# First attention of a two-layer model on one core: latents by batch, values inside the first step, scores ahead of value products, blocks that end without a GpSimd drain

## Chip, cores, metric

One core of a Trainium2 chip runs the whole program in one launch. The metric is device time in microseconds (us), the median of repeated runs. TensorE is called PE (its weight loads PEld), VectorE DVE, ScalarE ACT, GpSimd POOL, SyncE SP.

## What is computed

The reference is a chain of two layers on 2 sequences of 512 tokens and 512 features in float32: latent attention, feed-forward, grouped attention, feed-forward, then low-rank attention, feed-forward, causal attention, feed-forward. Nearly all of the edit is in the first attention, on x after a layer norm:

```
C_q  = x @ Wq_d + bq_d                    # 12 latents a token
C_kv = x @ Wkv_d + bkv_d                  # 4 latents a token, keys and values
q = (C_q @ W_qk + b_qk) as 32 heads of 4
attn = softmax(q . C_kv / sqrt(4))        # 32 heads, 512 x 512 each, per sequence
V = (C_kv @ Wv_u + bv_u) as 32 heads of 16
out = attn @ V
```

## The kernel before

`build` (L3390) runs ten blocks one after the other: loads, layer norm, then each attention with a feed-forward chain behind it. A block is an `nc.Block()` inside a `with ExitStack()`. At its end every engine issues a drain, all meet at a barrier, and `Names.release` (L68) clears the block's semaphores (L70) and runs one more barrier (L71), which have a POOL drain each. The trace books a block's own drains and barrier on the line of its `with`: 1333 is the first attention, 1649 the second, 2856 the fourth (`attn1b_block`), 249 and 599 the feed-forward chains.

`attn0a_block` (L1309) is the first attention. Float32 products are made of three fp32r matmuls on high and low parts (`mm3`, L35).

**Ahead of its steps.** SP loads the weights (L1373 to 1378); one of its loads is `bv`, the value bias repeated on 128 partitions. ACT starts only when all six loads of `s_load` are there (L1400). PE makes four latent tiles (12 matmuls each, L1512): key latents of batch 0 and 1, then query latents of batch 0 and 1. ACT takes each out of PSUM with its bias and then makes high parts of all 1024 tokens (L1409) and a part of the keys (L1410); DVE makes low parts (L1456) and the keys (L1458). Then PE projects values for eight 128-token tiles (L1522), three matmuls of 4 rows a tile, into the two banks that the scores use later, and DVE adds `bv` on the way out (L1462). The query projection of step 0 (L1590) and its first scores (L1594) come behind all that.

**The steps.** There are 16 steps, one for 4 heads and one batch, each cut into 8 groups g. The engines' programs are loops over step and g written out by hand (PE L1594, DVE L1498, ACT L1434); each engine works in that order, and semaphores tie them together.

- *Scores* (`scores`, L1547): two matmuls of 32 rows, for two heads, in the row groups 2a and 2a+1 of the array, with a = g % 2. DVE takes the maximum over the keys (`maximum`, L1471). There are two banks, so scores g wait for maximum g-2.
- *Maxima* (`turn_maxima`, L1540): four transposes; DVE adds them to the queries (`shift`, L1479).
- *Scores by key* (`scores_by_key`, L1560), a step later: 16 matmuls u of 32 rows, in row group u % 4, each followed on ACT by an exponential (`exponential`, L1419). With two banks, matmul u waits for exponential u-2 and, at u = 0, for the shift.
- *Value products* (`times_v`, L1571): four a step, each 8 matmul records that use all 128 rows. *Back to tokens* (`back_to_tokens`, L1583): four transposes of the result, which DVE divides by the sum (`to_tokens`, L1486).
- *Query projection* of the next step (`project_queries`, L1534): three matmuls of 13 rows in row group 0; ACT (`signed_queries`) and DVE (`mix_queries`) finish it.

In group g of step s PE does, in this order: scores (s, g); the two scores by key u = 2g-2 and 2g-1 of the step before (u = 14 and 15 in group 0 of the step after); the transposed maxima at g = 0; value products at g = 0, 2, 4 and 6; the query projection at g = 2; back to tokens at g = 5. Rows of scores (s, g) and of its two scores by key are always in different halves of the array: at even g the scores have row groups 0 and 1, the scores by key 2 and 3, and at odd g the other way round.

POOL clears buffers, adds the output bias to the residual (L1396) and is done by 51 us. In `attn1b_block` POOL has 134 DMAs of its own to issue (128 on L2977 and L2979, 6 on L2958) and ends with the masking of the last scores (L2995).

Of the kernel before, what the change touches and what calls it, by code (L numbers as in the profile page):

```python
# [25 lines left out]
P = 128  # L26
# [47 lines left out]
def load_block(nc, m, d):  # L74
# [3 lines left out]
    with ExitStack() as ctx:  # L78
# [6 lines left out]
        block = ctx.enter_context(nc.Block())  # L85
# [36 lines left out]
def layernorm_block(nc, m, prefix):  # L122

    with ExitStack() as ctx:
# [10 lines left out]
        block = ctx.enter_context(nc.Block())  # L135
# [106 lines left out]
def ffn0_chain(nc, m, d, prefix, project=None):  # L242
# [6 lines left out]
    with ExitStack() as ctx:  # L249
# [31 lines left out]
        block = ctx.enter_context(nc.Block())  # L281
# [305 lines left out]
def ffn1_chain(nc, m, d, prefix, project=False):  # L587
# [11 lines left out]
    with ExitStack() as ctx:  # L599
# [36 lines left out]
        block = ctx.enter_context(nc.Block())  # L636
# [672 lines left out]
def attn0a_block(nc, m, d, prefix):  # L1309
# [4 lines left out]

    QLAT, KVLAT, HD = 12, 4, 16
    ROWS = 3 * KVLAT
# [16 lines left out]
    with ExitStack() as ctx:  # L1333
# [9 lines left out]
        bv, out_bias = n.sb("bv", [P, DIM]), n.sb("out_bias", [P, DIM])  # L1343
# [23 lines left out]
        block = ctx.enter_context(nc.Block())  # L1367
        LOADS = 6
        aux_flat = aux[:, :, :].rearrange("p t q -> p (t q)")

        @block.sync
        def _(sp):
            for dst, name in ((down[:, :, :], "a0_down"), (down_bias[:, :], "a0_down_bias"), (wqk[:, :], "a0_wqk"),  # L1373
                              (wv[32:32 + KVLAT, :], "a0_wv"), (row_kind[:, :], "a0_row_kind")):
# [4 lines left out]
            sp.wait_ge(s_lo, 4)  # L1379
# [3 lines left out]
            sp.wait_ge(s_hi, 5)  # L1383
            sp.wait_ge(s_kmix, 1)
            m.prefetch(sp, 0, m.pre[0][:, :].rearrange("p (k o) -> p k o", k=KT),
                       d["a0_wo"].rearrange("(k p) o -> p k o", p=P))
# [12 lines left out]
        def _(act):  # L1399
# [3 lines left out]
            act.activation(wv_hi[32:32 + KVLAT, :], wv[32:32 + KVLAT, :], ACT.Copy).then_inc(s_hi, 1)  # L1403
            for g in range(4):
# [27 lines left out]

            signed_queries(0)
            for step in range(STEPS + 2):  # L1434
                for g in range(NG):
                    if g == 0 and step >= 2:
                        exponential(step - 2, NU - 2)
                        exponential(step - 2, NU - 1)
                    if g >= 1 and 1 <= step <= STEPS:
                        exponential(step - 1, 2 * g - 2)  # L1440
                        exponential(step - 1, 2 * g - 1)
                    if g == 2 and step >= 2:
                        output(step - 2)
                    if g == 3 and step + 1 < STEPS:
                        signed_queries(step + 1)

        @block.vector
        def _(dve):
            for g, (lo, full, hi) in enumerate(((down_lo[:, :, :], down[:, :, :], down_hi[:, :, :]),
                                                (wqk_lo[:, :], wqk[:, :], wqk_hi[:, :]),  # L1450
                                                (wv_lo[32:32 + KVLAT, :], wv[32:32 + KVLAT, :],
                                                 wv_hi[32:32 + KVLAT, :]))):
                dve.wait_ge(s_hi, g + 1)
                dve.tensor_tensor(lo, full, hi.bitcast(F32), ALU.subtract).then_inc(s_lo, 1)
            dve.wait_ge(s_hi, 4)
            dve.tensor_tensor(lat_lo[:, :], lat[:, 1, :], lat_hi[:, :].bitcast(F32), ALU.subtract).then_inc(s_lo, 1)  # L1456
            dve.wait_ge(s_hi, 5)
            dve.scalar_tensor_tensor(keys[:, :], lat[:, 0, :], row_kind[:, 1:2], key_part[:, :].bitcast(F32),  # L1458
                                     ALU.mult, ALU.add).then_inc(s_kmix, 1)
            for t in range(TILES):  # L1460
                dve.wait_ge(s_vps, t + 1)
                dve.tensor_tensor(values[:, t, :, 0:HD], proj[t % 2].rearrange("p (h x) -> p h x", x=HD),  # L1462
                                  bv[:, :].rearrange("p (h x) -> p h x", x=HD), ALU.add).then_inc(s_v, 1)
# [46 lines left out]
        def _(pe):  # L1510
            pe.wait_ge(s_lo, 1)
            for g in range(4):  # L1512
                if g >= 2:
                    pe.wait_ge(s_latev, g - 1)
                for k in range(KT):
                    last = mm3(pe, proj[g % 2], pair(down_hi, down_lo, slice(None), k, bass.ts(g // 2, P)),
                               pair(m.xnT_hi, m.xnT_lo, slice(None), k, bass.ts(g % 2, SEQ)),
                               start=k == 0, stop=k == KT - 1)
                last.then_inc(s_lat, 1)
            pe.wait_ge(s_lo, 4)  # L1520
            pe.wait_ge(s_latev, 4)
            for t in range(TILES):  # L1522
# [11 lines left out]
            def project_queries(step):  # L1534
                turn, b = divmod(step, BATCH)
                aux_free(("Q", step))
# [10 lines left out]
            def scores(step, g):  # L1547
# [4 lines left out]
                if g == 0:  # L1552
                    pe.wait_ge(s_q, step + 1)
                for e in range(2):
# [5 lines left out]
            def scores_by_key(step, u):  # L1560
# [28 lines left out]

            project_queries(0)  # L1590
# [25 lines left out]
def attn0b_block(nc, m, d, prefix):  # L1616
# [32 lines left out]
    with ExitStack() as ctx:  # L1649
# [46 lines left out]
        block = ctx.enter_context(nc.Block())  # L1696
# [529 lines left out]
def attn1a_block(nc, m, d, prefix):  # L2226
# [40 lines left out]
    with ExitStack() as ctx:  # L2267
# [44 lines left out]
        block = ctx.enter_context(nc.Block())  # L2312
# [515 lines left out]
def attn1b_block(nc, m, d, prefix):  # L2828
# [27 lines left out]
    with ExitStack() as ctx:  # L2856
# [41 lines left out]
        block = ctx.enter_context(nc.Block())  # L2898
# [407 lines left out]
def lay_out_attention(o, a):  # L3306
# [11 lines left out]
    bias[0:12, 1], bias[12, 1], bias[32:36, 1] = a["L0_attn_a_bq_d"], 1.0, a["L0_attn_a_bkv_d"]  # L3318
    o["a0_down_bias"] = bias
# [4 lines left out]
    o["a0_wv"], o["a0_bv"] = a["L0_attn_a_Wv_u"], a["L0_attn_a_bv_u"]  # L3324
# [163 lines left out]
```

## Time and profile before

| | us |
|---|---|
| median of 3 runs (lowest to highest) | 2502.71 (2499.04 to 2507.53) |
| the profiled execution, own time | 2466.62 |
| its span, first to last instruction | 2464.9 |
| busy: PE / DVE / ACT / POOL | 2196.4 / 1449.0 / 1121.2 / 691.5 |
| granted PE clock, mean | 0.955 |
| first attention, 31.4 to 313.4 | 282.0 |

A row of the timeline reads: start, duration, engine, line, operation, output<-inputs, partitions x elements, how many instructions are merged into the row; in brackets how long the engine was idle before it, and what ended that. A matmul's form begins with rows*columns of the array. PE's ends are modelled, so starts are what counts.

### The profile page before, as it was taken

The page shows a single profiled execution, that of the slowest core. Times are in us where ns is not written, and L with a number is a line of the kernel's source. Part 1 is how long each engine was busy: PE and PEld are TensorE (multiplying, and loading weights), DVE is VectorE, ACT ScalarE, POOL GpSimd, SP SyncE. Part 2 cuts the span into 40 slices and gives each one's busy share as a digit, 9 for nine tenths or more (in the row PEclk, how much of TensorE's full clock was granted, in tenths as well). Part 3 has the DMA queues.
Part 4 walks back from the last instruction along what each step waited for, and adds up shares of the span by engine and source line. Part 5 has one row for each costly group of instructions (what it writes and reads, how often), then busy time and mean ns, then how long its engine had stood idle before and what let it go on. Part 6 is the DMA issues. An engine that isn't in the chain of part 4 may idle for free. (4 is left out here: it accounts for less than half of the span.)

```text
span 2464.9 us, 33960 instructions
## 1 busy us (share of the span) xinstructions
PE 2196.4 (89%) x11760; PEld 1516.3 (62%) x11760; DVE 1449.0 (59%) x2655; ACT 1121.2 (45%) x2710; POOL 691.5 (28%) x871
## 2 busy tenths in 40 slices
PE   4899898878999999999987799999999986899978
PEld 3333366756776777777765666766766664555447
DVE  4787665426655655655646455555555555657746
ACT  2467653214444444444434455545555533325543
POOL 2000000545444444444330111111111121346611
PEclk9699999989999999999999899999999987989989
DMA  2000013651111111111001100000000011453400
GB/s 65 25 1 1 1 58 119 151 125 52 31 39 49 34 39 49 34 39 35 14 35 54 44 32 32 1 32 32 32 32 3 18 48 45 149 98 69 78 22 35
DMA packets 93757, 114.07 MB, mean 46 GB/s; under 512 B 36547, under 2 KB 51267, under 8 KB 91414
## 3 DMA queue, kind: packets, MB, share of 16 engines
q1 hardware_dynamic: 45590, 73.63, 9.2%
q0 software_dynamic: 48000, 38.28, 7.0%
q8 instruction: 98, 1.61, 0.3%
q14 instruction: 69, 0.57, 0.1%
HBM read 84.49 MB, written 27.26 MB: 45 GB/s over the span
## 5 line engine op out<-in xcount | busy, mean ns | idle before, releaser
L1811 POOL TENSOR_TENSOR attn0b_probs<-attn0b_probs,attn0b_recip 128x128 f32<-128x128 f32 (+3 forms) x256 | 192.4, 772 | 225.3 <-DVE attn0b_recip L2050 225.2
L2446 ACT ACTIVATE attn1a_probs<-attn1a_scores,attn1a_negmax 128x128 f32<-128x128 f32 (+3 forms) x256 | 132.5, 522 | 175.5 <-DVE attn1a_negmax L2563 175.5
L1917 ACT ACTIVATE attn0b_probs<-attn0b_scores,attn0b_negmax 128x128 f32<-128x128 f32 (+3 forms) x256 | 132.7, 523 | 149.5 <-DVE attn0b_negmax L2043 148.3
L1477 DVE TENSOR_REDUCE attn0a_negmax<-attn0a_by_query 128x2 f32<-128x1024 f32 x128 | 151.3, 1220 | 37.4 <-PE attn0a_by_query L1556 37.3
L1925 ACT ACTIVATE attn0b_probsT<-attn0b_turned 128x128 f32<-128x128 f32 (+3 forms) x128 | 56.0, 437 | 245.1 <-PE attn0b_turned L2191 244.7
L2204 PE MATMUL attn0b_out<-attn0b_probsT,attn0b_v_now 128*128 128x512 f32 x320 | 154.6, 614 | 12.1 <-DVE attn0b_probsT L2057 12.1
L2376 POOL TENSOR_TENSOR attn1a_q_tok<-attn1a_part_a,attn1a_part_b 128x256 f32<-128x256 f32 x64 | 47.0, 734 | 350.0 <-DVE attn1a_part_b L2588 350.0
L2563 DVE TENSOR_REDUCE attn1a_negmax<-attn1a_scores 128x2 f32<-128x256 f32 (+3 forms) x128 | 105.6, 825 | 52.5 <-PE attn1a_scores L2772 50.5
L2043 DVE TENSOR_REDUCE attn0b_negmax<-attn0b_scores 128x2 f32<-128x256 f32 (+3 forms) x128 | 104.8, 819 | 46.2 <-PE attn0b_scores L2180 46.2
L2784 PE MATMUL attn1a_turned<-ident_f,attn1a_probs 128*128 128x128 f32 x640 | 114.2, 276 | 17.9 <-DVE attn1a_probsT L2571 16.1
L37 PE MATMUL attn0b_aux<-attn0b_wo_hi,attn0b_oT_hi 128*128 128x512 f32 x256 | 126.4, 494 | 1.4 <-DVE attn0b_oT_lo L2061 1.4
L1568 PE MATMUL attn0a_by_key<-attn0a_shifted,attn0a_keys 32*128 32x512 f32 x256 | 104.5, 521 | 18.3 <-ACT probsT_odd L1424 9.0
L2191 PE MATMUL attn0b_turned<-ident_f,attn0b_probs 128*128 128x128 f32 x640 | 94.8, 275 | 23.4 <-POOL attn0b_probs L1811 22.0
L2784 PEld LDWEIGHTS attn1a_turned<-ident_f,attn1a_probs 128*128 128x128 f32 x640 | 76.0, 140 | 56.0 <-ACT attn1a_probs L2446 24.3
L2066 DVE TENSOR_TENSOR x_resident<-x_resident,attn0b_aux 128x512 f32<-128x512 f32 x64 | 44.1, 689 | 104.6 <-PE attn0b_aux L39 104.6
L2191 PEld LDWEIGHTS attn0b_turned<-ident_f,attn0b_probs 128*128 128x128 f32 x640 | 75.8, 140 | 48.3 <-POOL attn0b_probs L1811 32.6
L37 PE MATMUL attn0b_aux<-xnT,attn0b_wq_hi 128*128 128x512 f32 x240 | 100.7, 420 | 2.1 <-ACT attn0b_q_raw L1938 2.1
L2176 PE MATMUL attn0b_scores<-attn0b_kT_hi,attn0b_qT_hi 128*128 128x128 f32 (+3 forms) x256 | 91.7, 358 | 10.5 <-DVE attn0b_qT_lo L2037 10.5
L39 PE MATMUL attn0b_aux<-attn0b_wo_lo,attn0b_oT_hi 128*128 128x512 f32 x256 | 100.7, 393 | 0.0
L38 PE MATMUL attn0b_aux<-attn0b_wo_hi,attn0b_oT_lo 128*128 128x512 f32 x256 | 100.5, 393 | 0.0
L1778 POOL TENSOR_TENSOR attn0b_wq_lo<-pre,attn0b_wq_hi 128x512 fp32r<-128x512 f32 x32 | 42.8, 1341 | 189.0 <-ACT attn0b_wq_hi L1876 189.0
L2571 DVE COPY attn1a_probsT<-attn1a_turned 128x128 f32<-128x128 f32 (+3 forms) x128 | 62.5, 489 | 56.6 <-PE attn1a_turned L2784 56.3
(507 smaller groups left out, 6254.8 us busy)
## 6 DMA issues: line engine op xcount, KB each, us to landing
pre<-in_b_o SPq DMA_DIRECT2D x16, 1024.0 KB, 5.5
pre<-in_b_q SPq DMA_DIRECT2D x8, 1024.0 KB, 6.3
pre<-in_b_kv SPq DMA_DIRECT2D x5, 1024.0 KB, 5.2
attn0b_vals<-attn0b_v_out SPq DMA_DIRECT2D x16, 256.0 KB, 4.6
attn0b_keys_hi<-attn0b_part_hi POOLq DMA_DIRECT2D x32, 128.0 KB, 4.8
attn0b_keys_lo<-attn0b_part_lo POOLq DMA_DIRECT2D x32, 128.0 KB, 7.4
attn0b_v_now<-attn0b_vals SPq DMA_DIRECT2D x16, 256.0 KB
attn0b_kT_hi<-attn0b_keys_hi POOLq DMA_DIRECT2D x16, 256.0 KB, 3.2
```

The costliest lines, as they stand in the source:

```text
L37: pe.matmul(out, lhs[0], rhs[0], start=start, stop=False)
L39: return pe.matmul(out, lhs[0], rhs[1], start=False, stop=stop)
L1477: dve.tensor_reduce(into, by_query[g % 2][:, :, :], AX.X, ALU.max, negate=True).then_inc(s_max, 1)
L1568: pe.matmul(by_key[u % 2][:, :], keys[rows, bass.ts(b * QT + kt, P)], shifted[rows, step % 2, :], start=True, stop=True).then_inc(s_by_key, 1)
L1811: pool.tensor_tensor(x, x, recip[:, r % 2, e:e + 1].broadcast_to([P, (qt + 1) * P]), ALU.mult).then_inc(s_scaled, 1)
L1917: act.activation(probs[:, r % 2, e, 0:width], scores[r % 2][:, e, 0:width], ACT.Exp, bias=negmax[:, r % 2, e:e + 1], accum_out=sums[:, r % ...
L2043: dve.tensor_reduce(negmax[:, r % 2, :], scores[r % 2][:, :, 0:(qt + 1) * P], AX.X, ALU.max, negate=True).then_inc(s_max, 1)
L2191: last = pe.transpose(turned[:, e, k, :], probs[:, r % 2, e, bass.ts(k, P)], m.ident[:, :])
L2204: last = pe.matmul(out[:, :, :].rearrange("v g q -> v (g q)"), v_now[:, b, k, :], probsT[:, at % 2, k, :, :].rearrange("p g q -> p (g q)") ...
L2446: act.activation(probs[:, r % 2, e, 0:width], scores[r % 2][:, e, 0:width], ACT.Exp, bias=negmax[:, r % 2, e:e + 1], accum_out=sums[:, h % ...
L2563: dve.tensor_reduce(negmax[:, r % 2, :], scores[r % 2][:, :, 0:(qt + 1) * P], AX.X, ALU.max, negate=True).then_inc(s_max, 1)
L2784: last = pe.transpose(turned[:, k, :], probs[:, r % 2, e, bass.ts(k, P)], m.ident[:, :])
```

## The change

In `attn0a_block`:

- Latent tiles go batch by batch: keys and queries of batch 0, then keys of batch 1, the query projection of step 0, and the queries of batch 1. Splitting into high and low parts and mixing of keys are done per batch, the second half on DVE behind the first maximum of step 0.
- The value bias is a fifth row of the value weights against a row of ones in the latents (row 36). The load of `bv` and the addition on DVE go; ACT copies the values out of PSUM instead.
- The values are projected tile by tile in the eight groups of step 0, into the banks of the scores by key, which are idle then.
- PE's order in a group is now: the two scores by key, the scores of the *next* group, maxima, value products, query projection (at g = 1 instead of 2), a value projection in step 0, back to tokens. ACT makes its part of the next queries at g = 2 instead of 3, ahead of the copy of the output.

In all blocks `nc.Block(no_gpsimd_drain=True)` leaves POOL's drain out of the end of the block; the other engines drain as before, and the barrier is one of semaphores alone. `release` is not touched.

```diff
-        block = ctx.enter_context(nc.Block())
+        block = ctx.enter_context(nc.Block(no_gpsimd_drain=True))
...
+    VROWS = slice(32, 32 + KVLAT + 1)
...
-            sp.dma_start(bv[:, :], d["a0_bv"].partition_broadcast(P)).then_inc(s_load, 16)
...
+            def latents(g):
                 act.wait_ge(s_lat, g + 1)
-                act.activation(lat[:, g // 2, bass.ts(g % 2, SEQ)], proj[g % 2], ACT.Identity,
-                               bias=down_bias[:, g // 2:g // 2 + 1]).then_inc(s_latev, 1)
-            act.wait_ge(s_latev, 4)
-            act.activation(lat_hi[:, :], lat[:, 1, :], ACT.Copy).then_inc(s_hi, 1)
-            act.activation(key_part[:, :], lat[:, 0, :], ACT.Copy, scale=row_kind[:, 0:1]).then_inc(s_hi, 1)
+                act.activation(lat[:, g % 2, bass.ts(g // 2, SEQ)], proj[g % 2], ACT.Identity,
+                               bias=down_bias[:, g % 2:g % 2 + 1]).then_inc(s_latev, 1)
+            def split_latents(b):
+                act.wait_ge(s_latev, 2 * (b + 1))
+                act.activation(lat_hi[:, bass.ts(b, SEQ)], lat[:, 1, bass.ts(b, SEQ)], ACT.Copy).then_inc(s_hi, 1)
+                act.activation(key_part[:, bass.ts(b, SEQ)], lat[:, 0, bass.ts(b, SEQ)], ACT.Copy,
+                               scale=row_kind[:, 0:1]).then_inc(s_hi, 1)
+            def copy_values(t):
+                act.wait_ge(s_vps, t + 1)
+                act.activation(values[:, t, :, 0:HD], by_key[t % 2][:, :].rearrange("p (h x) -> p h x", x=HD),
+                               ACT.Copy).then_inc(s_v, 1)
...
+            latents(0)
+            latents(1)
+            split_latents(0)
+            latents(2)
             signed_queries(0)
+            latents(3)
+            split_latents(1)
             for step in range(STEPS + 2):
                 for g in range(NG):
+                    if step == 0:
+                        copy_values(g)
...
+                    if g == 2 and step + 1 < STEPS:
+                        signed_queries(step + 1)
                     if g == 2 and step >= 2:
                         output(step - 2)
-                    if g == 3 and step + 1 < STEPS:
-                        signed_queries(step + 1)
...
                         maximum(step, g)
+                    if step == 0 and g == 0:
+                        low_latents(1)
+                        mix_keys(1)
...
+            def project_values(t):
+                pe.wait_ge(s_lo, 4 + t // QT)
                 if t >= 2:
                     pe.wait_ge(s_v, t - 1)
-                mm3(pe, proj[t % 2], pair(lat_hi, lat_lo, slice(32, 32 + KVLAT), bass.ts(t, P)),
-                    pair(wv_hi, wv_lo, slice(32, 32 + KVLAT)), start=True, stop=True).then_inc(s_vps, 1)
+                mm3(pe, by_key[t % 2][:, :], pair(lat_hi, lat_lo, VROWS, bass.ts(t, P)),
+                    pair(wv_hi, wv_lo, VROWS), start=True, stop=True).then_inc(s_vps, 1)
...
+                if step == 0 and u == 0:
+                    pe.wait_ge(s_v, TILES)
...
+            latents(0)
+            latents(1)
+            latents(2)
             project_queries(0)
-            pe.wait_ge(s_v, TILES)
-            pe.wait_ge(s_kmix, 1)
+            latents(3)
             pe.wait_ge(s_ones, 3)
+            scores(0, 0)
             for step in range(STEPS + 2):
                 for g in range(NG):
-                    if step < STEPS:
-                        scores(step, g)
                     if g == 0 and step >= 2:
                         scores_by_key(step - 2, NU - 2)
                         scores_by_key(step - 2, NU - 1)
                     if g >= 1 and 1 <= step <= STEPS:
                         scores_by_key(step - 1, 2 * g - 2)
                         scores_by_key(step - 1, 2 * g - 1)
+                    after = NG * step + g + 1
+                    if after < NG * STEPS:
+                        scores(after // NG, after % NG)
                     if g == 0 and 1 <= step <= STEPS:
                         turn_maxima(step - 1)
                     if g in (0, 2) and step >= 2:
                         times_v(step - 2, 2 + g // 2)
                     if g in (4, 6) and 1 <= step <= STEPS:
                         times_v(step - 1, (g - 4) // 2)
-                    if g == 2 and step + 1 < STEPS:
+                    if g == 1 and step + 1 < STEPS:
                         project_queries(step + 1)
+                    if step == 0:
+                        project_values(g)
                     if g == 5 and step >= 2:
                         back_to_tokens(step - 2)
...
+    bias[36, 1] = 1.0
...
+    o["a0_wv"] = np.concatenate([a["L0_attn_a_Wv_u"], a["L0_attn_a_bv_u"][None]], 0)
```

## Rows read from the trace of the kernel before

**Rows 1.** Windows of the first attention: length, busy us (count) per engine, PEclk, DMA.

```profile
60.60:101.40 40.80, 34.15 (x115) 15.95 (x113) 27.87 (x30) 11.96 (x21) 0.00 (x0) 0.50 0.13 45
101.60:312.00 210.40, 189.35 (x1105) 72.25 (x1103) 156.05 (x169) 145.50 (x269) 0.00 (x0) 0.97 0.00 1
```

**Rows 2.** Timeline of ACT and PE, first attention ahead of its steps.

```profile
38.16 1.06 ACT L1401 ACTIVATE pre_r<-pre 128x1024 fp32r<-128x1024 f32 x1 [7.74 <-DMA attn0a_bv<-in_a_bv]
...
54.86 0.40 PE L39 MATMUL attn0a_by_query<-xnT,pre_r 128*128 128x512 f32 x1
58.38 0.50 PE L37 MATMUL attn0a_by_query<-attn0a_wv_hi,attn0a_lat_hi 4*128 4x512 f32 x1 [3.12 <-DVE attn0a_lat_lo L1456]
...
69.65 0.80 PE L1556 MATMUL attn0a_by_query<-attn0a_keys,attn0a_queries 32*128 32x512 f32 x4 [1.71 <-DVE attn0a_queries L1467]
```

**Rows 3.** Timeline of DVE, the same stretch and the first two shifts.

```profile
57.10 1.22 DVE L1456 TENSOR_TENSOR attn0a_lat_lo<-pre,attn0a_lat_hi 128x1024 fp32r<-128x1024 f32 x1 [11.99 <-ACT attn0a_lat_hi L1409]
...
81.60 0.69 DVE L1483 TENSOR_TENSOR attn0a_shifted<-attn0a_aux,attn0a_queries 128x512 fp32r<-128x512 f32 x1
...
98.62 0.69 DVE L1483 TENSOR_TENSOR attn0a_shifted<-attn0a_aux,attn0a_queries 128x512 fp32r<-128x512 f32 x1 [0.69 <-PE attn0a_aux L1544]
```

**Rows 4.** DMA view: the bias load; windows view, 37 to 38 us (last column GB/s).

```profile
attn0a_bv<-in_a_bv SPq DMA_DIRECT2D x1, 256.0 KB
...
37.00:38.00 1.00, 0.00 (x0) 0.00 (x0) 0.00 (x0) 0.00 (x0) 0.00 (x0) 1.00 0.63 217
```

**Rows 5.** Timeline of PE in one step at the full clock.

```profile
240.57 0.49 PE L1568 MATMUL attn0a_by_key<-attn0a_shifted,attn0a_keys 32*128 32x512 f32 x2
240.87 0.42 PE L1556 MATMUL attn0a_by_query<-attn0a_keys,attn0a_queries 32*128 32x512 f32 x2
...
242.23 0.50 PE L1568 MATMUL attn0a_by_key<-attn0a_shifted,attn0a_keys 32*128 32x512 f32 x1
242.66 1.07 PE L1577 MATMUL attn0a_out<-attn0a_probsT,attn0a_values 128*32 128x512 f32 x8
243.65 0.50 PE L37 MATMUL attn0a_aux<-attn0a_lat_hi,attn0a_wqk_hi 13*128 13x512 f32 x1
...
244.46 0.39 PE L1568 MATMUL attn0a_by_key<-attn0a_shifted,attn0a_keys 32*128 32x512 f32 x1
```

**Rows 6.** Timeline of DVE, from one shift to the next in that step.

```profile
239.74 0.68 DVE L1483 TENSOR_TENSOR attn0a_shifted<-attn0a_aux,attn0a_queries 128x512 fp32r<-128x512 f32 x1
...
244.69 1.23 DVE L1477 TENSOR_REDUCE attn0a_negmax<-attn0a_by_query 128x2 f32<-128x1024 f32 x1 [1.27 <-PE attn0a_by_query L1556]
...
253.53 0.68 DVE L1483 TENSOR_TENSOR attn0a_shifted<-attn0a_aux,attn0a_queries 128x512 fp32r<-128x512 f32 x1
```

**Rows 7.** Timeline of ACT in that step.

```profile
243.79 0.60 ACT L1431 ACTIVATE attn0a_o_sb<-attn0a_out 128x512 f32<-128x512 f32 x1 [0.43 <-PE attn0a_out L1577]
```

**Rows 8.** Drains by line: duration ns min/median/max, first and last start.

```profile
L2856 POOLq DRAIN  x1: 11202/11202/11202, 2366.9 to 2366.9; - x1
L2856 DVEq DRAIN  x1: 458/458/458, 2369.7 to 2369.7; - x1
...
L1649 POOLq DRAIN  x1: 5598/5598/5598, 1285.0 to 1285.0; - x1
...
L1649 DVEq DRAIN  x1: 721/721/721, 1302.1 to 1302.1; - x1
...
L70 POOLq DRAIN  x11: 60/105/133, 11.2 to 2464.5; - x11
```

**Rows 9.** Fourth attention's end: last POOL work, last POOL DMAs (line view), PE's restart.

```profile
2366.88 0.63 POOL L2995 TENSOR_SCALAR_AFFINE_SELECT probsT_odd<-probsT_odd 128x512 f32<-128x512 f32 x1 [0.27 <-ACT probsT_odd L3042]
...
L2979 POOL DMA_DIRECT2D attn1b_q_mix<-attn1b_q_spread x32: 505/525/600, 2171.7 to 2339.3; - x32
DMA to landing us min/median/max: 2.8/3.2/5.3
...
2379.01 1.08 PE L936 MATMUL ffn_after_b_p_turned<-ident_f,attn1b_tok 128*128 128x128 f32 x4 [9.64 <-PEq L71]
```

More of the change, by code:

```diff
@@ L134, in layernorm_block @@
         s_xn, s_turned, s_hi, s_lo = [n.sem(k) for k in ("xn", "turned", "hi", "lo")]
-        block = ctx.enter_context(nc.Block())
+        block = ctx.enter_context(nc.Block(no_gpsimd_drain=True))
         @block.vector
@@ L280, in ffn0_chain @@
             n.sem(k) for k in ("load", "ones", "bias", "bias_lo", "bias_parts", "y", "x")]
-        block = ctx.enter_context(nc.Block())
+        block = ctx.enter_context(nc.Block(no_gpsimd_drain=True))
         whole = lambda w: w.rearrange("p k o -> p (k o)")
@@ L635, in ffn1_chain @@
         of_experts = lambda t: (2, 0, 1)[t % 3]
-        block = ctx.enter_context(nc.Block())
+        block = ctx.enter_context(nc.Block(no_gpsimd_drain=True))
         half = lambda x, q: x[:, HALF * q:HALF * (q + 1)]
@@ L1342, in attn0a_block @@
         wv_hi, wv_lo = n.sb("wv_hi", [P, DIM], F32R), n.sb("wv_lo", [P, DIM], F32R)
-        bv, out_bias = n.sb("bv", [P, DIM]), n.sb("out_bias", [P, DIM])
+        out_bias = n.sb("out_bias", [P, DIM])
         row_kind = n.sb("row_kind", [P, 4])
@@ L1366, in attn0a_block @@
         s_pv, s_osb, s_recip, s_out = [n.sem(k) for k in ("pv", "osb", "recip", "tokens")]
-        block = ctx.enter_context(nc.Block())
-        LOADS = 6
+        block = ctx.enter_context(nc.Block(no_gpsimd_drain=True))
+        LOADS = 5
         aux_flat = aux[:, :, :].rearrange("p t q -> p (t q)")
@@ L1382, in _ @@
                        d["ffn0_w"].rearrange("(k p) o -> p k o", p=P))
[L1383 to L1384 removed]
+            sp.wait_ge(s_hi, 7)
+            sp.wait_ge(s_kmix, 2)
             m.prefetch(sp, 0, m.pre[0][:, :].rearrange("p (k o) -> p k o", k=KT),
@@ L1402, in _ @@
             act.activation(wqk_hi[:, :], wqk[:, :], ACT.Copy).then_inc(s_hi, 1)
[L1403 to L1404 removed]
+            act.activation(wv_hi[VROWS, :], wv[VROWS, :], ACT.Copy).then_inc(s_hi, 1)
+            def latents(g):
                 act.wait_ge(s_lat, g + 1)
[L1406 to L1410 removed]
+                act.activation(lat[:, g % 2, bass.ts(g // 2, SEQ)], proj[g % 2], ACT.Identity,
[9 more added lines that the diff above has]
+                               ACT.Copy).then_inc(s_v, 1)
             def signed_queries(step):
@@ L1450, in _, with low_latents, mix_keys @@
                                                 (wqk_lo[:, :], wqk[:, :], wqk_hi[:, :]),
-                                                (wv_lo[32:32 + KVLAT, :], wv[32:32 + KVLAT, :],
-                                                 wv_hi[32:32 + KVLAT, :]))):
+                                                (wv_lo[VROWS, :], wv[VROWS, :], wv_hi[VROWS, :]))):
                 dve.wait_ge(s_hi, g + 1)
                 dve.tensor_tensor(lo, full, hi.bitcast(F32), ALU.subtract).then_inc(s_lo, 1)
[L1455 to L1463, printed above, removed]
+            def low_latents(b):
+                half = bass.ts(b, SEQ)
+                dve.wait_ge(s_hi, 4 + 2 * b)
+                dve.tensor_tensor(lat_lo[:, half], lat[:, 1, half], lat_hi[:, half].bitcast(F32),
+                                  ALU.subtract).then_inc(s_lo, 1)
+            def mix_keys(b):
+                half = bass.ts(b, SEQ)
+                dve.wait_ge(s_hi, 5 + 2 * b)
+                dve.scalar_tensor_tensor(keys[:, half], lat[:, 0, half], row_kind[:, 1:2],
+                                         key_part[:, half].bitcast(F32), ALU.mult, ALU.add).then_inc(s_kmix, 1)
+            low_latents(0)
+            mix_keys(0)
             def mix_queries(step):
@@ L1510, in _, with latents @@
         def _(pe):
-            pe.wait_ge(s_lo, 1)
-            for g in range(4):
+            def latents(g):
                 if g >= 2:
@@ L1535, in project_queries @@
                 turn, b = divmod(step, BATCH)
+                pe.wait_ge(s_lo, 4 + min(step, 1))
                 aux_free(("Q", step))
@@ L1553, in scores @@
                     pe.wait_ge(s_q, step + 1)
+                    pe.wait_ge(s_kmix, 1 + min(step, 1))
+                if step == 0 and g < 2:
+                    pe.wait_ge(s_latev, 3 + g)
                 for e in range(2):
@@ L1695, in attn0b_block @@
         s_raw = n.sem("raw")
-        block = ctx.enter_context(nc.Block())
+        block = ctx.enter_context(nc.Block(no_gpsimd_drain=True))
         def query_bank(c):
@@ L2311, in attn1a_block @@
         s_copied = [n.sem("copied_first"), n.sem("copied_second")]
-        block = ctx.enter_context(nc.Block())
+        block = ctx.enter_context(nc.Block(no_gpsimd_drain=True))
         def half(y, heads, h):
@@ L2897, in attn1b_block @@
         s_pv, s_osb, s_recip, s_out = [n.sem(k) for k in ("pv", "osb", "recip", "tokens")]
-        block = ctx.enter_context(nc.Block())
+        block = ctx.enter_context(nc.Block(no_gpsimd_drain=True))
         LOADED = 16 * 4
```

13 lines of the change are left out of this document (5 added, 8 removed).

## Prediction

> **What bounds the kernel now.** I read the page first, for the stages, then the windows of the first attention, the timelines of its engines, and the drains and waits at the blocks' ends. The profiled execution took 2466.62 us (1.7 of them outside the span); the median of the runs is 2502.71, 1.46% more. The sum below is in microseconds of the profiled execution and is stretched by 1.0146 at the end. About 0.3%, 7.5 us, is what a measurement of this kernel can tell from no change.
>
> Most of the program is not edited beyond its blocks' ends. The first attention has two parts. Ahead of its steps the engines take turns: PE's latents end at 54.86 + 0.40 = 55.26, PE then stands for 3.12 us, projects values from 58.38 to about 67.9 (the next row's 69.65 less its idle 1.71), and the first scores start at 69.65 [rows 2]. The first shift comes at 81.60 and the second at 98.62 [rows 3]. The clock of this stretch matters: from 60.6 to 101.4 it is granted at 0.50, the lower level of 1.2 GHz, and PE is busy 34.15 of 40.80 us; behind that it is 0.97, PE busy 189.35 of 210.40 us, DVE only 156.05 and ACT 145.50 [rows 1]. So from step 2 on PE alone is nearly full, as far as its modelled ends can be read. What sets the step is a chain that goes from PE to ACT and back: a score by key, its exponential, the one after next, and value products between. A step lasts 253.53 - 239.74 = 13.79 us, in which DVE once stands for 1.27 us for scores behind value products [rows 6].
>
> **The part ahead of the steps.** Removed from the path: the standing PE, the whole value projection, and DVE's additions. In the new order the first scores come behind the last latents and the three matmuls of the first query projection, which as pipelined records of 0.40 take between 0.4 and 1.2; I take 0.7: 55.26 + 0.7 = 56.0 instead of 69.65. Everything of batch 0 that they need (splits, keys, queries) is made beside latents 3 and 4. From the first scores to the shift there passed 81.60 - 69.65 = 11.95. New in this stretch on DVE are low parts and keys of batch 1, behind the first maximum and ahead of all others: half of 1.22 [rows 3] and about as much for the keys, 1.2. So the shift falls at 56.0 + 11.95 + 1.2 = 69.15, gain 12.4. That holds if the eight value projections hide beside the maxima. If they don't, a group takes its projection, (67.9 - 58.38)/8 = 1.2, and its scores, 0.80/2 = 0.4 [rows 2], in place of a maximum of 1.23 [rows 6]: 8 x 1.6 - 8 x 1.23 = 3.0 more, with the keys' 1.2 hidden in it: gain 10.6. ACT's eight copies have an idle engine. I take 11.6.
>
> The load of `bv`: ACT's start at 38.16 was released by it [rows 2]; 256 KB at 217 GB/s are 1.2 us [rows 4]. SP issues one load fewer, and `out_bias`, which follows, only feeds POOL. Bounds 0 (another load lands just as late) and 1.2; taken 1.2. Together -12.8; bounds -10.6 and -13.6.
>
> **The steps.** What PE does is the same; its order differs. Two matmuls in other row groups start together, but scores follow a score by key of their own row group by 0.30 (240.57 to 240.87), and value products, which take all rows, follow a score by key by 0.43 (242.23 to 242.66) [rows 5]. Before, scores and scores by key had different halves. Now scores (g+1) come behind two scores by key in the same half, so what comes behind both starts 0.30 later: the maxima's transposes at g = 0 and the value products at g = 2, 4 and 6. That is 4 x 0.30 = +1.2, as the next scores by key wait for their end. Back to tokens is hidden, because PE waits for exponentials there. In return the query projection leaves the place behind the value products of g = 2: the second of the next scores by key came 244.46 - 243.65 = 0.81 later for it [rows 5]. Not all of it is won: ACT's next exponential can't start before the copy of the output, 243.79 + 0.60 = 244.39 [rows 7], which itself gets 0.3 later. I take 0.7 of it. Net +0.5 a step. Bounds: value products that don't have to wait for the scores, -0.7; all of the 1.2 with 0.4 won, +0.8. There are 15 steps from shift to shift, 14 at the full clock: 14 x 0.5 = +7; step 1, at half clock, twice that: +1. Sum +8, bounds -11 and +12. The tail behind the last shift has no scores left and stays.
>
> ACT's part of the next queries moves ahead of the copy of the output. Queued behind it are the copy and the next exponential; but these wait for value products anyway. It lets DVE mix earlier, and DVE has slack [rows 1]. The changed SP waits release prefetches needed 200 us later: nothing.
>
> **The drains.** At the end of the fourth attention POOL's drain lasts 11.20 us from 2366.9, to 2378.1, while DVE, the last of the others, is through at 2369.7 + 0.46 = 2370.2 [rows 8]. POOL's own last work takes 0.63 of it, and its last DMA was issued at 2339.3 and landed some 3.2 later: nothing it should wait for [rows 9]. PE restarts at 2379.01 after 9.64 idle [rows 9]. Without this drain: 2378.1 - 2370.2 = -7.9. Bounds 0 and -9.6, the whole of PE's stand. The other long one, 5.6 us from 1285.0, ends at 1290.6; DVE's at 1302.8 covers it [rows 8]: nothing. If that cover went, POOL would be late by what is left; it is 12 us wide. The other blocks: POOL is early, nothing.
>
> [...]
>
> **Sum:** -12.8 + 8.0 - 7.9 = -12.7 of 2466.6; times 1.0146, -12.9: 2502.7 - 12.9 = 2489.8.
>
> **Rivals.**
> 1. *The drain moves.* `release` still has a POOL drain per block, 0.06 to 0.13 us, but always right behind a full one [rows 8], so the trace can't show what it costs alone. If the work is real, it falls to L70, after the meeting: in the fourth attention 2370.2 + (11.20 - 0.63) = 2380.8, 2.7 later than 2378.1; in the second, which was covered, 5.6 come into the open. Instead of -7.9, +8.3: sum +3.5, 2506.3, above before. It decides where this drain costs over 4.8 us in all. For it: POOL stood 10 us with nothing left. Against: a drain that clears semaphores need not wait for what a block's end does.
> 2. *DVE's waits were the bound.* Scores ahead of value products remove the 1.27 wait, and value products lose nothing. At half of it, 0.64, in 15 steps, -9.6 instead of +8: sum -30.3, 2472.0. For: DVE works nearly without a gap in the second half of a step. Against: ACT and DVE both have slack [rows 1].
> 3. *The clock stays up.* PE no longer stands 3.1 us behind the latents, and the fall at 60.6 [rows 1] came soon after that and a stretch of thin work. If it doesn't fall, step 1 takes 13.79 instead of 98.62 - 81.60 = 17.02 [rows 3], and step 0 about 1 less: -4.2, sum -16.9, 2485.6. Against: step 0 still has little for PE.
> 4. *The drain edit gives nothing*: POOL has something of its own to finish that the barrier waits for all the same. Sum -4.8, 2497.8. [...]
>
> **How the numbers follow.** The forecast 0.47, rivals in order 0.15, 0.14, 0.12, 0.12. The forecast is faster by over 7.5 in about 8 of 10, its terms being uncertain by 6; so are rivals 2 and 3 nearly always; rivals 1 and 4 mostly stay within 7.5. Faster 0.38 + 0.14 + 0.11 + 0.02 = 0.65, slower 0.04 of rival 1 and 0.04 for mishaps in the steps, 0.08, same 0.27. The range leaves out rival 2 and the upper half of rival 1: it begins below rival 3 and the forecast with its bounds (-24 by the drain's and the steps' better halves, 2479) and ends at 2507.
>
> **What would show it.** First shift at 69 (81.60 before). Its second some 18 us later, and steady steps of 14.3; 13.1 says rival 2. Between scores by key and value products 0.7 instead of 0.43. Clock of the window 60 to 90 at 0.5; 1.0 says rival 3. No POOL drain on the fourth attention's block, PE's stand there 1.7 instead of 9.64, and L70's drains at 0.1; 5 to 11 says rival 1. The first attention 277 instead of 282. Wrong it would be above all by the sign of the steps, where 15 small terms of one kind add up.

## The result and the profile after

The changed kernel is slower, by less than one per cent: ratio 1.0065 of the kernel before, 95% interval 1.0042 to 1.0089. The medians of 42 executions each are 2500.02 us (2487.79 to 2526.63) and 2498.13 us (2465.72 to 2516.71), only 0.08% apart. The ratios in this document compare the means of executions within 1.5% of the fastest of their kernel, which here leaves out the 12 longest of the kernel before and the longest of the changed one; over all 42 the means are 2491.92 and 2502.22 us, ratio 1.0041.

The times of the kernel before fall into two groups, and all that follows needs this: 12 of its 42 executions took 2466 to 2474 us, the other 30 took 2485 to 2517, and the profiled one of [rows 1] (2466.62 us) belongs to the first group. The changed kernel has no execution below 2487.

The profiled execution after took 2496.59 us, span 2494.8, 30 us more than the one before. The first attention grew by 38.6 (from 281.4 to 320.0, between the ends of the semaphore clears around it), the fourth shrank by 8.0 (296.2 to 288.2), and all other stages together moved by less than 1.5.

**The first shift.** Timelines of ACT and DVE of the changed kernel, first attention: the first ACT instruction, and the first two shifts.

```profile
37.49 1.06 ACT L1402 ACTIVATE pre_r<-pre 128x1024 fp32r<-128x1024 f32 x1 [6.97 <-DMA attn0a_row_kind<-in_a_row_kind]
```

```profile
70.43 0.69 DVE L1506 TENSOR_TENSOR attn0a_shifted<-attn0a_aux,attn0a_queries 128x512 fp32r<-128x512 f32 x1 [1.10 <-PE attn0a_aux L1570]
88.69 0.69 DVE L1506 TENSOR_TENSOR attn0a_shifted<-attn0a_aux,attn0a_queries 128x512 fp32r<-128x512 f32 x1 [1.78 <-PE attn0a_aux L1570]
```

They answer to [rows 2, 3]. The first shift is 11.2 us earlier than 81.60, and the second comes 18.26 behind it, 1.24 later than the old 17.02. ACT starts 0.7 earlier, now released by another load.

**The clock.** Windows of the changed kernel in the first attention: length, busy us (count) of PE, PEld, DVE, ACT, POOL, granted clock, DMA share, GB/s.

```profile
60.60:101.40 40.80, 39.01 (x135) 18.20 (x133) 25.90 (x24) 20.29 (x36) 0.00 (x0) 0.50 0.11 40
110.00:130.00 20.00, 19.48 (x72) 6.94 (x65) 11.44 (x12) 9.67 (x18) 0.00 (x0) 0.50 0.00 0
150.00:170.00 20.00, 18.47 (x111) 7.21 (x103) 15.85 (x19) 14.38 (x27) 0.00 (x0) 1.00 0.00 1
190.00:210.00 20.00, 19.48 (x75) 7.44 (x73) 10.63 (x12) 9.86 (x18) 0.00 (x0) 0.50 0.00 1
230.00:250.00 20.00, 19.48 (x75) 7.75 (x75) 10.71 (x12) 9.87 (x18) 0.00 (x0) 0.50 0.00 1
290.00:310.00 20.00, 18.47 (x111) 7.21 (x103) 15.84 (x19) 14.38 (x27) 0.00 (x0) 1.00 0.01 1
330.00:350.00 20.00, 17.23 (x60) 5.19 (x61) 0.68 (x2) 9.89 (x18) 0.00 (x0) 0.53 0.00 0
```

This is the loss. In [rows 1] the clock was granted at 0.50 until 101.4 and at 0.97 from there on. Here it stays at 0.50 (1.2 GHz) past 130, comes back, and falls again for most of some 80 us in the middle and once more in the tail. The reader should look at the counts beside the busy times: in the three half-clock windows from 110 to 250 PE shows 19.48 us busy, more than the 18.47 of a full-clock one, and yet 72 or 75 matmul records instead of 111.

Timeline of DVE of the changed kernel, three pairs of consecutive shifts: one step at the full clock, two at half clock.

```profile
174.17 0.69 DVE L1506 TENSOR_TENSOR attn0a_shifted<-attn0a_aux,attn0a_queries 128x512 fp32r<-128x512 f32 x1 [0.88 <-PE attn0a_aux L1570]
188.15 0.69 DVE L1506 TENSOR_TENSOR attn0a_shifted<-attn0a_aux,attn0a_queries 128x512 fp32r<-128x512 f32 x1 [0.88 <-PE attn0a_aux L1570]
...
229.00 0.69 DVE L1506 TENSOR_TENSOR attn0a_shifted<-attn0a_aux,attn0a_queries 128x512 fp32r<-128x512 f32 x1 [1.02 <-PE attn0a_aux L1570]
249.85 0.69 DVE L1506 TENSOR_TENSOR attn0a_shifted<-attn0a_aux,attn0a_queries 128x512 fp32r<-128x512 f32 x1 [1.78 <-PE attn0a_aux L1570]
271.04 0.69 DVE L1506 TENSOR_TENSOR attn0a_shifted<-attn0a_aux,attn0a_queries 128x512 fp32r<-128x512 f32 x1 [1.78 <-PE attn0a_aux L1570]
```

A step at the full clock takes 13.98 us (13.79 before [rows 6]), one at half clock up to 21.19. The 14 steps from the second shift to the last took 239.2 us instead of 197.6.

**The order inside a step.** Timeline of PE of the changed kernel, full clock, the stretch that answers to [rows 5].

```profile
162.26 0.98 PE L1599 MATMUL attn0a_by_key<-attn0a_shifted,attn0a_keys 32*128 32x512 f32 x2
162.75 0.72 PE L1585 MATMUL attn0a_by_query<-attn0a_keys,attn0a_queries 32*128 32x512 f32 x2
163.40 1.06 PE L1608 MATMUL attn0a_out<-attn0a_probsT,attn0a_values 128*32 128x512 f32 x8
164.40 0.50 PE L1599 MATMUL attn0a_by_key<-attn0a_shifted,attn0a_keys 32*128 32x512 f32 x2
164.74 0.40 PE L1585 MATMUL attn0a_by_query<-attn0a_keys,attn0a_queries 32*128 32x512 f32 x2
```

The second score by key starts with the scores at 162.75 (they are the first one's row group and its own, so one of the two scores runs beside it and the other behind it), and the value products follow at 163.40: 0.65 later, where it was 0.43 before.

**The drain.** Line view of the fourth attention's block of the changed kernel, and PE's restart behind it; they answer to [rows 8, 9].

```profile
L2894 ACTq DRAIN  x1: 627/627/627, 2407.2 to 2407.2; - x1
L2894 PEldq DRAIN  x1: 698/698/698, 2407.8 to 2407.8; - x1
L2894 DVEq DRAIN  x1: 458/458/458, 2408.8 to 2408.8; - x1
```

```profile
2410.27 0.98 PE L936 MATMUL ffn_after_b_p_turned<-ident_f,attn1b_tok 128*128 128x128 f32 x4 [1.81 <-PEq L71]
```

No POOL drain is left there, and PE stands 1.81 us instead of 9.64. The drains of the clears:

```profile
L70 POOLq DRAIN  x11: 55/97/122, 11.3 to 2494.4; - x11
```

The work did not move there.

**The ledger of the two profiled executions:** start -11.2, step 1 +1.2, steps 2 to 15 +41.6, the tail behind the last shift +6.9 (16.4 to 23.3), drain -7.8: sum +30.7, of 30.0 measured. Of the 41.6 only 14 x 0.19 = 2.7 are the longer step at the full clock; the other 39 are steps that ran at half clock.

### The profile page after: what moved, and what is told of

The parts are those of the page before. It is cut to its first block and busy times, and to the rows that moved or that the text cites. A ratio compares the mean times of both kernels' runs of the same rounds, so it can differ in the third digit from the quotient of the medians.

```text
span 2494.8 us, 34014 instructions
## 1 busy us (share of the span) xinstructions
PE 2251.8 (90%) x11760; PEld 1539.2 (62%) x11760; DVE 1446.8 (58%) x2649; ACT 1127.4 (45%) x2720; POOL 692.2 (28%) x871
## 5 line engine op out<-in xcount | busy, mean ns | idle before, releaser
L1599 PEld LDWEIGHTS attn0a_by_key<-attn0a_shifted,attn0a_keys 32*128 32x128 f32 x256 | 43.1, 232 | 132.6 <-issue 55.7
L1599 PE MATMUL attn0a_by_key<-attn0a_shifted,attn0a_keys 32*128 32x512 f32 x256 | 110.4, 642 | 15.3 <-ACT probsT_odd L1434 7.6
L38 PE MATMUL attn0b_aux<-xnT,attn0b_wq_lo 128*128 128x512 f32 x240 | 96.5, 402 | 0.0
```

The lines of the kernel that those rows point to most:

```text
L38: pe.matmul(out, lhs[1], rhs[0], start=False, stop=False)
L1599: pe.matmul(by_key[u % 2][:, :], keys[rows, bass.ts(b * QT + kt, P)], shifted[rows, step % 2, :], start=True, stop=True).then_inc(s_by_key, 1)
```

## The experiments

Three theories stood at first: that the new **order** in the steps holds the clock down; that the new **start** does it; that it is **chance**, from execution to execution. Ratios are to the kernel before on the same chip, with 95% intervals.

**The drains alone** (in all eight block functions).

```diff
-        block = ctx.enter_context(nc.Block())
+        block = ctx.enter_context(nc.Block(no_gpsimd_drain=True))
```

> The kernel before with nothing but the drains left out of the blocks' ends. All theories: the fourth attention 296.2 -> 288.2 us, nothing elsewhere, ratio 0.997 (0.994 to 1.000). If the drain's work is real and moves into the clear of the semaphores, the second attention gets some 5 us longer and the ratio is 1.000 or above.

Measured: 0.9982 (0.9932 to 1.0032), 12 executions from 2464.18 to 2504.46, on both sides of the gap that the kernel before has too. The ratio can't resolve 8 us in such times; the trace can: PE's restart behind the fourth attention again comes after 1.81 us of idle, and L70's drains again last 0.06 to 0.12 us. The whole fourth attention took 291.5 us, though, where 288.2 was expected: in its middle (2187.6 to 2247.6) the granted clock was 0.77, and 0.86 in the same stretch of the kernel before and of the changed one. By luck this profiled execution was one of the long ones, and so it shows what the old first attention does in those. Timeline of DVE with three of its shifts, and two windows:

```profile
132.91 0.69 DVE L1483 TENSOR_TENSOR attn0a_shifted<-attn0a_aux,attn0a_queries 128x512 fp32r<-128x512 f32 x1 [0.69 <-PE attn0a_aux L1544]
153.56 0.69 DVE L1483 TENSOR_TENSOR attn0a_shifted<-attn0a_aux,attn0a_queries 128x512 fp32r<-128x512 f32 x1 [0.69 <-PE attn0a_aux L1544]
174.22 0.69 DVE L1483 TENSOR_TENSOR attn0a_shifted<-attn0a_aux,attn0a_queries 128x512 fp32r<-128x512 f32 x1 [0.69 <-PE attn0a_aux L1544]
```

```profile
150.00:170.00 20.00, 19.15 (x75) 6.91 (x71) 11.48 (x12) 9.74 (x18) 0.00 (x0) 0.50 0.00 1
...
210.00:230.00 20.00, 17.97 (x111) 6.86 (x103) 16.34 (x18) 13.87 (x27) 0.00 (x0) 1.00 0.01 2
```

These steps took 20.66 at half clock, one more did too, and three others 17 to 19; the first attention took 315.5 us in place of 281.4. This execution took 27 us more than the profiled one before (2494.07 against 2466.62), with the first attention 34.1 longer and the fourth 4.7 shorter. So in this long execution the extra time is not spread over the program: it is this stage's clock. That the 36 us from the profiled execution before to its median lie there too is concluded from this one trace.

**The order alone**, on the kernel before.

```diff
+            scores(0, 0)
...
-                    if step < STEPS:
-                        scores(step, g)
...
+                    after = NG * step + g + 1
+                    if after < NG * STEPS:
+                        scores(after // NG, after % NG)
...
-                    if g == 2 and step + 1 < STEPS:
+                    if g == 1 and step + 1 < STEPS:
                         project_queries(step + 1)
```

(and ACT's part of the queries ahead of the copy of the output, as in the change)

> The kernel before with only the new order inside the steps (scores of the next group ahead of value products, query projection at g = 1, its ACT part ahead of the output copy); old start, old drains. Theory 'order holds the clock down': half-clock stretches like those of the changed kernel (72 and 84 us instead of 41), steps of 21 us in them, first attention 305 to 325 us, ratio 1.004 to 1.015. Rival 'the new start does it': clock as in the kernel before, steps of 14.0 at the full clock, first attention 283 to 288, ratio 1.000 to 1.003. Rival 'chance': half-clock stretches come and go from execution to execution in every kernel, ratio 1.000.

Measured: 1.0102 (1.0050 to 1.0155), median 2521.79, all six executions above 2515. Full-clock steps of 13.97, half-clock steps of 21.17, half clock in three long stretches, first attention 332.6 us, above the expected 305 to 325. One of these stretches as a window:

```profile
190.00:210.00 20.00, 19.48 (x75) 7.55 (x67) 10.83 (x12) 9.24 (x17) 0.00 (x0) 0.50 0.00 1
```

**The new start alone** is the counterpart: the changed kernel with exactly these lines undone.

> The changed kernel with the old order inside the steps; its new start (latents by batch, values in step 0, bias as a row) and its blocks without the drain stay. Theory 'order holds the clock down': half clock only until about step 2, first shift at 70, first attention 268 to 274 us, ratio 0.990 to 0.994. Rival 'the new start does it': half clock for 70 us and more, first attention above 300 us, ratio 1.000 to 1.006. Rival 'chance': either, with a ratio of 0.995.

Measured: 0.9812 (0.9760 to 0.9864), median 2449.09; first shift at 69.26, steps of 13.77, first attention 276.2 us, 2 above the expected 268 to 274, and yet a ratio below the expected 0.990 to 0.994. The rival "start" falls with both runs, "chance" with the first, whose six executions all took longer than any of the kernel before on that chip: the order costs, the start and the drains pay. 2521.79 - 2500.02 (the change) = 22 is near the 19.0 that start and drains gave in the trace, though the two medians are from different chips.

**The other half of the rows.** If the harm comes from scores that queue behind scores by key of their own row groups, it should go away when the heads of the scores are swapped, with nothing moved in time:

```diff
-                qt, a = divmod(g, 2)
+                qt, a = g // 2, 1 - g % 2
```

(in `maximum` and in `scores`)

> The changed kernel with the two halves of the heads swapped in the scores and their maxima, so that the scores of the next group lie in other row groups than the two scores by key just ahead of them. Theory 'order holds the clock down, because scores now queue behind scores by key of their own row groups': value products follow scores by key by 0.43 again, a half-clock step is 2 us shorter than 21.2, a full-clock step 13.0 to 13.6, the half clock ends earlier, first attention 262 to 285 us, ratio 0.985 to 0.997. Rival 'the new start does it' or 'scores ahead of value products as such do it': the half clock lasts 70 us and more as in the changed kernel, ratio 1.000 to 1.007.

Measured: 0.9795 (0.9745 to 0.9845), below the expected 0.985 to 0.997; median 2443.35, first attention 265.9 us. Timeline of PE, the same place of a step, then two of DVE's shifts, then a window:

```profile
156.43 0.98 PE L1599 MATMUL attn0a_by_key<-attn0a_shifted,attn0a_keys 32*128 32x512 f32 x2
156.92 0.50 PE L1585 MATMUL attn0a_by_query<-attn0a_keys,attn0a_queries 32*128 32x512 f32 x2
157.35 1.06 PE L1608 MATMUL attn0a_out<-probsT_odd,attn0a_values 128*32 128x512 f32 x8
```

```profile
180.57 0.69 DVE L1506 TENSOR_TENSOR attn0a_shifted<-attn0a_aux,attn0a_queries 128x512 fp32r<-128x512 f32 x1 [0.65 <-PE attn0a_aux L1570]
193.67 0.69 DVE L1506 TENSOR_TENSOR attn0a_shifted<-attn0a_aux,attn0a_queries 128x512 fp32r<-128x512 f32 x1 [0.65 <-PE attn0a_aux L1570]
```

```profile
190.00:210.00 20.00, 17.76 (x118) 6.54 (x118) 17.38 (x19) 14.11 (x28) 0.00 (x0) 1.00 0.00 1
```

The value products are back at 0.43 behind the second score by key (156.92 to 157.35), a step takes 13.10, and the clock is full from 90 to 270 (0.99 on average from 88). The step lost 0.88 us by this one line, four times the 0.22 between 0.65 and 0.43.

**Which of the order's two moves.** First only the scores moved, with the query projection at g = 2 again; then the counterpart, only the query projection moved; then the old order with the swapped halves, which there makes the collision that it removed above.

> The changed kernel with the query projection and its ACT part back in their old places; only the scores of the next group stay ahead of the value products. Theory 'collision' (scores that wait for scores by key of their own row groups stretch the step, and the clock falls with it): full-clock steps of 13.9 to 14.8, half-clock stretches as in the changed kernel, first attention 310 to 335 us. Rival 'the query projection's move does it': steps of 13.8, clock held after step 1, first attention 272 to 280.

> The counterpart: new start, no drains, scores in their old place, only the query projection at g = 1 and its ACT part ahead of the output copy. Theory 'collision': full-clock steps of 13.0 to 13.8, clock held after step 2, first attention 264 to 278 us. Rival 'the query projection's move does it': steps of 14.0, first attention above 305.

> New start, no drains, the old order inside the steps, but the halves of the heads swapped, so that in the old order too scores and the two scores by key behind them share their row groups. Theory 'collision': full-clock steps of 14.0 to 15.0 instead of 13.8, long half-clock stretches with steps above 20.7, first attention 300 to 340 us. Rival 'scores ahead of value products as such do it': the place in the order is the old one, so steps of 13.8 and 272 to 280 us.

Measured: scores alone 1.0235 (1.0156 to 1.0313), first attention 367.4 us, above the expected 310 to 335, half-clock steps of 22.45. Queries alone 0.9783 (0.9709 to 0.9857), median 2438.16, first attention 261.6, steps of 13.21 and full clock from 89 to past 270. Old order with shared rows 1.0186 (1.0108 to 1.0263), first attention 367.5, above the expected 300 to 340, steps of 18.2 to 22.5. Neither this run nor the one with the scores alone has a whole step at the full clock ahead of its last one, so the full-clock steps that were expected of both couldn't be read. The collision does harm in both orders, and the query projection's move, which the change had beside it, is worth 0.58 a step (13.79 to 13.21). The scores' earlier place by itself is worth another 0.11 (13.21 to 13.10 in the run with the other half), so the step of the change adds up: -0.58 - 0.11 + 0.88 = +0.19.

**Does the collision drop the clock, or the longer step?** The collision was taken out of the question: new start, old order, and extra ACT work behind exponentials.

```diff
+                if u in (1, 9):
+                    act.activation(idle[:, step, u // 8, :], row_kind[:, :], ACT.Copy)
```

> New start, no drains, old order, with two tiny extra ACT instructions in each step behind exponentials 1 and 9; no row groups are shared. It asks whether a step that is longer by some 0.2 to 0.5 us is enough for the clock to fall. Theory 'pace' (the clock falls because PE gets less done in a microsecond, whatever the reason): full-clock steps of 14.0 to 14.3 and half-clock stretches of 40 us and more, first attention above 300 us. Theory 'collision as such' (what counts is matmuls that stand behind one another in the same rows): the clock holds after step 2 and first attention is 15 x 0.3 longer than with the old order, 278 to 284 us.

Measured: 0.9807 (0.9733 to 0.9880), but steps of 13.77: the tiny copies hid in ACT's idle time, so this run said nothing on the question. With copies of 128x512 behind exponentials 1 and 5, or 1, 5, 9 and 13:

> The slower old order again, now with an extra ACT copy of 128x512 (about 0.6 us) behind exponentials 1 and 5 of each step, since two tiny instructions left the step at 13.77; new start, no drains, no shared row groups. Full-clock steps of 14.0 to 14.8, thus at least as long as the changed kernel's 13.98. Theory 'pace': the clock falls for 40 us and more at a time behind step 2, first attention above 305 us. Theory 'collision as such': the clock holds behind step 2, first attention 277 to 292 us.

> The same with four such copies, behind exponentials 1, 5, 9 and 13: full-clock steps of 14.5 to 16. Theory 'pace': half clock in most steps, first attention above 320 us. Theory 'collision as such': the clock holds behind step 2, first attention 285 to 305 us.

Measured: medians 2486.82 and 2483.20 (the kernel before on that chip: 2510.40); first attention 308.7 and 318.0 us, full-clock steps of 14.41 in both (the last two copies added nothing to the step, so the second run is a repeat of the first and misses the 14.5 and the 320 us that were expected of it). Timeline of DVE of the first, then windows:

```profile
141.42 0.69 DVE L1510 TENSOR_TENSOR attn0a_shifted<-attn0a_aux,attn0a_queries 128x512 fp32r<-128x512 f32 x1 [0.69 <-PE attn0a_aux L1574]
160.07 0.69 DVE L1510 TENSOR_TENSOR attn0a_shifted<-attn0a_aux,attn0a_queries 128x512 fp32r<-128x512 f32 x1
174.49 0.68 DVE L1510 TENSOR_TENSOR attn0a_shifted<-attn0a_aux,attn0a_queries 128x512 fp32r<-128x512 f32 x1
```

```profile
110.00:130.00 20.00, 19.15 (x76) 7.15 (x76) 11.71 (x13) 10.77 (x21) 0.00 (x0) 0.54 0.00 1
130.00:150.00 20.00, 19.41 (x75) 7.10 (x75) 10.83 (x13) 10.02 (x20) 0.00 (x0) 0.50 0.00 0
150.00:170.00 20.00, 18.45 (x98) 7.31 (x97) 14.60 (x16) 14.80 (x28) 0.00 (x0) 0.85 0.00 1
170.00:190.00 20.00, 17.89 (x104) 6.70 (x103) 16.10 (x19) 13.94 (x26) 0.00 (x0) 0.91 0.00 1
190.00:210.00 20.00, 18.47 (x90) 6.73 (x82) 12.82 (x14) 11.70 (x23) 0.00 (x0) 0.68 0.00 1
```

0.64 us more a step, PE's order untouched and no shared rows: 32 us more of first attention than the same kernel without the copies (276.2), of which 14 x 0.64 = 9 are the copies and the rest is half clock. "Collision as such" falls as the only cause: a longer step without it is enough for the clock to fall. Whether the collision does more than lengthen the step is open. Steps 2 to 15 took 43.5 us more than 14 full-clock steps in the changed kernel, at 13.98 a step, and 30.7 and 38.8 more in these two runs, at 14.41.

**The other direction.** The kernel before, its start and drains as they were, with only the query projection moved.

> The kernel before with nothing but the query projection at g = 1 and its ACT part ahead of the output copy: old start, old drains, scores in their old place. Theory 'pace': full-clock steps of 13.2 as with the new start, and the clock holds behind step 2 in every execution, where the kernel before loses it in most; first attention 268 to 276 us, all times between 2450 and 2470, ratio 0.980 to 0.990. Rival 'the new start is what keeps the clock up': steps of 13.2, but long half-clock stretches in most executions, times spread over 30 us and more, ratio 0.992 to 1.000.

Measured: 0.9865 (0.9792 to 0.9938), all four executions between 2455.63 and 2462.70, first shift at 81.89, steps of 13.21, first attention 273.7, full clock from 101 to 290:

```profile
101.00:290.00 189.00, 174.70 (x1059) 67.52 (x1058) 156.44 (x166) 137.73 (x258) 0.00 (x0) 1.00 0.00 1
```

In these four executions a step shorter by 0.58 ended the spread that seven executions of the kernel before had on the same chip, 2471.63 to 2510.19.

**What beats both kernels.** The change with the scores in their old place (0.9783, 0.9709 to 0.9857) and the whole change with the halves swapped (0.9795, 0.9745 to 0.9845); they can't be told apart.

## Why the prediction was wrong

It put "faster" at 0.65 and the time at 2489.8; the kernel is slower, a case that had 0.08. The measured median lies in the range by luck: gains of 19 us that came about as foreseen met a loss that the prediction had nowhere.

**Right, and of the right size.** The start: first shift at 70.43 against 69 foreseen, a gain of 11.2 of 12.8, inside the bounds of 10.6 to 13.6. The bias load: 0.7 of 1.2. Step 1 at half clock: 1.24 longer, foreseen 1. The drain: 7.8 of 7.9; the rival that it moves into the clear is dead, and so is the rival that it gives nothing. The Trainium skill, "VectorE: DVE Perf Modes", section "The DRAIN you can't avoid", gives some 12 ns for boilerplate drains from a kernel's preamble and postamble. The drain here stood at the end of a block and lasted 11.2 us [rows 8], and leaving it out took 7.8 us off PE's wait, so that figure can't be carried over to it.

**Right in kind, mis-sized.** The term "what comes behind both starts 0.30 later, 4 x 0.30 = +1.2" measured 4 x 0.22 = 0.88, because one of the two scores starts beside the second score by key and only the other behind it. The query projection's 0.7 measured 0.58, and the scores' earlier place itself, which the sum had at nothing, gave 0.11. The net, foreseen as +0.5 a step, is +0.19 at the full clock, so this term was forecast too dear and not too cheap. The second rival, DVE's waits as the bound with steps of 13.1, isn't what the change did. Its step length appeared, 13.10, once the collision was taken out, but most of the way there is the query projection's move (13.21).

**The step that failed** is "there are 15 steps from shift to shift, 14 at the full clock", taken from [rows 1] as if the clock were a property of the stage. In the changed kernel most of steps 2, 3 and 8 to 11 and the tail ran at half clock, and the first attention, foreseen at 277 us, took 320.0: 39 + 6.9 us, which ate the start and the drains; of the tail the prediction had said that it stays. The rival on the clock looked only the other way, that it might not fall at all. In its place the runs showed: at steps of 13.1 and 13.2 us the clock held from step 2 or 3 on in the profiled executions, and the executions of each of those three kernels lay within 13 us of each other; at 13.98 and 14.41 it fell again and again; and at the old 13.79 with the old start it held in some executions and fell in others. So, beside an execution in which the old step held the clock, the new order with its 0.19 us more a step cost not 14 x 0.19 = 2.7 but some 40. No run made the step longer by just 0.19 without shared row groups, so how much of the 40 the length alone would cost is not shown.

**The second failing step** is the stretch by 1.0146. The prediction saw that its profiled execution was 36 us below the median and spread the difference evenly. In the sum this moved only 0.2 us (-12.7 to -12.9), but in the long execution of the run with the drains alone the extra time lay in one stage, the one that the change was about. It was the warning that this stage's clock does not always hold.

What stays open: why a longer step lets the clock fall, and why the old step showed no such spread in ten executions with the new start (2441.67 to 2456.99, those with the tiny copies counted in), where with the old start most took the longer time. No run took the new start apart.

## What to carry to other kernels

When the profiled execution is a per cent away from the median, find the stage that makes the difference before pricing anything; if it is the granted clock, a small lengthening of that stage can cost many times its sum (here some 40 us for 2.7), and a small shortening can pay more than its sum too. When small matmuls are reordered, write down the row groups of neighbours: the same change with the halves swapped has the ratio 0.9795 where it had 1.0065. And price the parts of a change by themselves on the chip: here the start, the drains and the query projection paid, and the scores on shared row groups hid them all.

## What the hardware showed that was not expected

At half clock PE looked busier, not idler: 19.48 of 20 us with 75 matmul records, at the full clock 18.47 with 111, and the clock stayed at 0.50 from 60 to past 130 us with PE busy for 93% or more of that time. The Trainium skill, "TensorE: Matmul & The Clock Gate", section "What's actually happening", says that the throttled clock is the default and that activity releases it. The windows alone can't test this: a matmul of the value products takes 1.06 us in the window from 230 to 250 and 0.60 in the one from 150 to 170, so fewer matmuls in a window are what a low clock makes anyhow. The runs agree in so far as the kernels that did the same matmuls in shorter steps (13.1 and 13.2 us) kept the higher level and those with longer ones (13.98 and 14.41) lost it; the busy share of the profile would have told the opposite.

The matmuls' price for sharing rows is in the trace too: the value products start 0.43 us behind the second score by key when the pair of scores between them lies in other rows, and 0.65 when it shares rows with the two scores by key.

The drain of POOL lasted 11.2 us [rows 8] with POOL's last DMA landed long before [rows 9]. What it did in that time no run shows.
